# Graph layers on one core: the messages of layer 1 by plain scatter and one-hot sums instead of scatter-adds, and the edge counts built in layer 3

### What does this kernel compute?

```python
diff = pseudo[:, None, :] - mu[None, :, :]
logw = jnp.sum(-0.5 * diff ** 2 / (1e-14 + sigma[None] ** 2), axis=-1)
gaussian = jnp.exp(logw)
msg = x[col] * gaussian                                        # col = dst
out = jax.ops.segment_sum(msg, row, num_segments=x.shape[0])   # row = src
```

### What was edited?

Layer 1 no longer adds rows of equal `src` in masks before it writes. Each message gets a 33rd element, the low seven bits of `src`. A tile's rank among all messages of its group with the same high digit (`src` over 128, 98 values) is computed by one-hot matrices and triangular matmuls, carried from one column group to the next. GpSimd writes the message by a plain indirect scatter to the row of that rank in one of four DRAM areas (groups of 52, 48, 48 and 48 tiles). A group that is complete is read back in units of 24 columns of 128 messages; per column a mask of the low digit (VectorE) and a matmul (TensorE) sum it, a scan with restart flags adds up the pairs of columns of one high digit, and ScalarE stores the running sums. The units of a group run beside the tiles of the next group; the 42 units of the last group run after the last tile. A gather then fetches, for each high digit, its last running sum. The sizes of the groups by digit come from a histogram that the preparation now makes. The areas are cleared by writes of zeros. The building of the edge counts moves wholly to layer 3, two chunks side by side; its mask `ol` is made by one operation per slot instead of one for several.

```diff
+GROUPS = (52, 48, 48, 48)
+UD = 12
+UT = 2 * UD
+NU = 44
+SPAN = 2048
+MW = F + 1
+LATE_UNITS = 42
+HB1, HB2 = 13, 8
...
+                for i, k, s, m_ in sets():
...
+                        for h, (to, n) in enumerate(((tens, HB1), (units_, HB2))):
+                            last = e.tensor_tensor(to[r][0:ST * m_, :, :, :].rearrange("p x j b -> p j x b"),
+                                                   bc(bc(iotab[0:ST * m_, 0:n], 1, HX), 1, CH),
+                                                   bc(digits[i][0:ST * m_, h, :, r * HX:(r + 1) * HX], 3, n), ALU.is_equal)
...
+                        for x in range(HX):
+                            last = e.matmul(pn[:, k, :], tens[r][0:ST * m_, x, :, :].rearrange("p j b -> p (j b)"),
+                                            units_[r][0:ST * m_, x, :, :].rearrange("p j b -> p (j b)"),
+                                            start=(i % 2 == 0 and r == 0 and x == 0), stop=(i % 2 == 1 and r == 1 and x == HX - 1))
...
-            e.tensor_tensor(ol[:, 0:m, :], bc(A["iotal"][:, :], 1, m), bc(kt[:, 0, s:s + m], 2, P), ALU.is_equal)
...
+            for x in range(x1 - x0):
+                e.tensor_scalar(ol[:, x, :], A["iotal"][:, :], kt[:, 0, s + x:s + x + 1], None, ALU.is_equal)
...
-                            e.indirect_dma_start(out=d_acc[i],
-                                                 out_offset=bass.IndirectOffsetOnAxis(ap=ix[k][:, t:t + 1], axis=0),
-                                                 in_=mo[k][:, t * F:(t + 1) * F], in_offset=None, compute_op=ALU.add
-                                                 ).then_inc(S(f"bank{i}"), 16)
...
+                            e.indirect_dma_start(out=d_msg[k],
+                                                 out_offset=bass.IndirectOffsetOnAxis(ap=ix[n][:, t:t + 1], axis=0),
+                                                 in_=ms[n][:, t % CH * ST + t // CH, :], in_offset=None
+                                                 ).then_inc(S(f"mw{n}"), 16)
...
+                    def nodes(h, q0_, q1_):
...
+                        for i in range(q0_, q1_):
+                            last = e.tensor_scalar(node[h][:, i, :], iota[:, :], M[h][:, i, F:F + 1], None, ALU.is_equal)
+                        last.then_inc(S("node"), 1)
...
+                        e.tensor_tensor_scan(acc[h][:, :, :].rearrange("p f x -> p (f x)"), runs[h][:, :],
+                                             part[h][:, :, :].rearrange("p f x -> p (f x)"), 0.0, ALU.mult, ALU.add).then_inc(S("av"), 1)
...
+                        e.tensor_tensor(bucket[k][:, :, :], bc(iota[:, 0:NB], 1, T), bc(hf[:, :], 2, NB), ALU.is_equal
+                                        ).then_inc(S("bk"), 1)
...
-                        for c in range(ST):
-                            e.wait_ge(S("sr"), 1)
-                            e.sem_inc(S("sr"), -1)
-                            e.tensor_tensor(eq[k][:, c * CH:(c + 1) * CH, :], sr[:, :, :],
-                                            bc(sf[k][:, c * CH:(c + 1) * CH], 2, P), ALU.is_equal).then_inc(S("eqd"), 1)
-                        counts(1)
...
+                        e.tensor_tensor(taken[:, :, :], ranked[:, :, :], bucket[k][:, :, :], ALU.mult).then_inc(S("vc"), 1)
...
+                        e.tensor_reduce(place[:, :], taken[:, :, :], axis=X, op=ALU.add).then_inc(S("vc"), 1)
...
+                    def ranks_out(c):
+                        e.wait_ge(S("rk"), 1)
+                        e.sem_inc(S("rk"), -1)
+                        e.activation(ranked[:, c * CH:(c + 1) * CH, :], rank[:, :, :], ACT.Copy).then_inc(S("re"), 1)
...
+                    def below(k, c, begin=None):
+                        e.wait_ge(S("rv"), 1)
+                        e.sem_inc(S("rv"), -1)
+                        so_far = ranked[:, (c - 1) % ST * CH:(c - 1) % ST * CH + CH, :] if begin is None else base[:, begin, :, :]
+                        e.matmul(ranks_, final[:, :], so_far.rearrange("p j b -> p (j b)"), start=True, stop=False)
+                        e.matmul(ranks_, uptob[:, :], of_bucket(k, c), start=False, stop=True).then_inc(S("rk"), 1)
...
+                    def collect(h, q0_, q1_):
...
+                        for i in range(q0_, q1_):
+                            e.matmul(part[h][:, :, 1 + i // 2], node[h][:, i, :], M[h][:, i, 0:F], start=(i % 2 == 0),
+                                     stop=(i % 2 == 1))
...
-                        for t in range(T):
-                            last = e.matmul(pcnt[:, t:t + 1], eqb[:, t, :], halves[:, 0:1], start=True, stop=True)
...
-                        for t in range(T):
-                            last = e.matmul(pm[:, t, :], eq[k][:, t, :], ms[:, t % CH * ST + t // CH, :],
-                                            start=True, stop=True)
...
+                    with e.Fori(0, LATE_UNITS // 2 - 1) as it:
+                        for h in range(2):
+                            unit_nodes(1 - h)
+                            add_up(h)
+                            added(h)
...
-                    over_chunks(e, LATE, chunk)
...
+                    over_pairs(e, chunk)
```

More of the change, by code:

```diff
@@ L36 @@
 BANKS = 4
+GROUPS = (52, 48, 48, 48)
[6 more added lines that the diff above has]
+HB1, HB2 = 13, 8
+for _n in GROUPS:
+    assert (_n * T * P + NB * 255) // 256 <= NU * UD
+assert (GROUPS[-1] * T * P + NB * 255) // 256 <= LATE_UNITS * UD and NU * UT <= SPAN and HB1 * HB2 >= NB
 PB = 16
@@ L425, in gnn_kernel, with sets @@
             none = sb(st, "none", [1, P], I32)
-            byrow = sb(st, "byrow", [NB, P])
-            before = sb(st, "before", [NB, P])
+            byrow, before = hs[0:NB, :], cum[0:NB, :]
             turned = ps(st, "turned", [P, P])
+            stores = (lo_i[:, :].bitcast(BF16), lo[:, :])
+            digits = [stores[i // 6][:, i % 6 * 2 * SW:(i % 6 + 1) * 2 * SW].rearrange("p (h j x) -> p h j x", h=2, j=CH)
+                      for i in range(2 * BANKS)]
+            HX = P // 2
+            tens, units_ = ([of[:, :].bitcast(BF16)[:, CH * HX * x:CH * HX * (x + n)]
+                             .rearrange("p (x j b) -> p x j b", j=CH, b=n) for of in (hi_i, dB)]
+                            for x, n in ((0, HB1), (HB1, HB2)))
+            def sets():
+                for k, n in enumerate(GROUPS):
+                    for i, (s0, m) in enumerate(((0, F), (F, n - F))):
+                        yield 2 * k + i, k, sum(GROUPS[:k]) + s0, m
+            pn = ps(st, "pn", [CH * HB1, BANKS, CH * HB2])
             sA = AG[:, :, :].rearrange("p a f -> p (a f)").bitcast(I32)
@@ L718, in gnn_kernel @@
             pk = [ps(st, f"pk{j}", [P, 3, P]) for j in range(2)]
+            B = HB1 * HB2
+            spread = [sb(st, f"spread{k}", [CH * HB1, CH, HB1, HB2]) for k in range(BANKS)]
+            sums = sb(st, "sums", [P, BANKS, B])
+            sums_i = sb(st, "sums_i", [P, BANKS, B], I32)
+            pairs = sb(st, "pairs", [P, BANKS, B])
+            until = sb(st, "until", [P, BANKS, B])
+            since = sb(st, "since", [P, BANKS, B])
+            some = sb(st, "some", [P, BANKS, B])
+            diag = sb(st, "diag", [NB, BANKS, NB])
+            column = sb(st, "column", [NB, 2, BANKS])
+            order = sb(st, "order", [P, NU, UD + 1])
+            opens = [sb(st, f"opens{k}", [NB, NU * (UD + 1)]) for k in range(2)]
+            same = sb(st, "same", [F, BANKS, NU, UD + 1])
+            pH = [ps(st, f"pH{k}", [P, CH, B]) for k in range(BANKS)]
+            MANY = NU * (UD + 1) // 2
+            pF = [ps(st, f"pF{h}", [F, MANY]) for h in range(2)]
             def blocks_of(i):
@@ L735, in _ @@
                     e.dma_start(subT[:, :], d_sub.rearrange("(p b) -> p b", p=P)).then_inc(S("lt"), 16)
+                    e.wait_ge(S("same"), 1)
+                    e.sem_inc(S("same"), -1)
+                    for k in range(BANKS):
+                        e.dma_start(d_flag[k, :].rearrange("(u f x) -> f u x", f=F, x=UD + 1), same[:, k, :, :]
+                                    ).then_inc(S("ck"), 16)
                     e.wait_ge(S("keys"), NSB)
@@ new lines, in _ @@
+                    for k in range(BANKS):
+                        e.wait_ge(S("pH"), 1)
+                        e.sem_inc(S("pH"), -1)
+                        e.tensor_reduce(sums[:, k, :], pH[k][:, :, :].rearrange("p j b -> p b j"), axis=X, op=ALU.add
+                                        ).then_inc(S("vc"), 1)
+                    done(BANKS)
+                    e.tensor_scalar(sums_i[:, :, :], sums[:, :, :], 255.0, None, ALU.add).then_inc(S("vc"), 1)
+                    done()
+                    e.tensor_scalar(sums_i[:, :, :], sums_i[:, :, :], 8, None, ALU.arith_shift_right).then_inc(S("vc"), 1)
@@ new lines, in _ @@
+                    done()
+                    e.tensor_copy(pairs[:, :, :], sums_i[:, :, :]).then_inc(S("vc"), 1)
+                    done()
+                    for k in range(BANKS):
```

(166 more changed lines are left out.)

715 lines of the change are left out of this document (404 added, 311 removed).

### Where does the old version spend its time?

The page is one execution under the profiler, slowest core; times in us unless marked ns, Lnnn a source line. Parts: engine busy times, 40 slices in busy tenths (PEclk is TensorE's granted clock), DMA queues, the critical chain, the costliest instruction groups (busy, mean ns, idle before and its releaser), DMA issues. The chain is left out here.

```text
span 18469.9 us, 290794 instructions
## 1 busy us (share of the span) xinstructions
PE 12586.8 (68%) x92471; PEld 7194.1 (39%) x92471; DVE 11151.7 (60%) x19689; ACT 3072.5 (17%) x5120; POOL 11856.7 (64%) x10055
## 2 busy tenths in 40 slices
PE   0465555555555558888888864666666666999998
PEld 0344433333333335555555541222222222555554
DVE  2465554444444469999999985333333335667776
ACT  0122222222222211111111110111111110000000
POOL 4788888888888867777777767777777772000000
PEclk6565555555555579999999996777777777999999
DMA  8344444444444442222222224555555553688887
GB/s 316 43 37 39 38 38 39 36 38 37 36 37 37 36 62 64 63 64 64 64 64 64 64 51 58 90 89 88 90 89 88 90 83 115 237 281 279 289 279 257
DMA packets 3778478, 1817.18 MB, mean 98 GB/s; under 512 B 2956641, under 2 KB 3551914, under 8 KB 3758858
## 3 DMA queue, kind: packets, MB, share of 16 engines
q1 hardware_dynamic: 1777244, 1336.91, 26.8%
q0 software_dynamic: 669312, 166.80, 12.0%
q10 hardware_dynamic: 1330864, 300.38, 9.4%
HBM read 1474.43 MB, written 392.90 MB: 101 GB/s over the span
## 5 line engine op out<-in xcount | busy, mean ns | idle before, releaser
L1992 POOL DMA_INDIRECT xg<-d_tab,s_i x3136 | 3298.3, 1052 | 1072.3 <-issue 937.0
L2527 POOL DMA_INDIRECT xg<-d_tab,s_i x3136 | 2994.4, 955 | 958.2 <-issue 903.1
L2247 PE MATMUL pR<-w,H 128*128 128x384 f32 x6272 | 2384.8, 504 | 690.7 <-PEq L2241 690.4
L1394 POOL DMA_INDIRECT d_acc<-AG,ix x1568 | 2470.3, 1575 | 527.2 <-issue 464.1
L1394 POOL DMA_INDIRECT d_acc<-T,ix x1568 | 2463.9, 1571 | 523.1 <-issue 440.6
L2911 PE MATMUL pacc<-nodes,HB 128*32 128x512 fp8e4 x47040 | 2679.2, 381 | 116.2 <-PEq L2955 116.2
L1747 PE MATMUL pm<-ms,eq 128*128 128x32 f32 x6272 | 1365.7, 399 | 921.7 <-PEq L1745 921.6
L2564 DVE TENSOR_TENSOR_SCAN U<-mU,U,up 128x512 f32<-128x512 f32 x392 | 501.5, 1279 | 2385.0 <-DVEq L2563 2380.0
L2911 PEld LDWEIGHTS pacc<-nodes,HB 128*32 128x32 f16 x47040 | 1344.9, 97 | 1323.3 <-issue 159.9
L2247 PEld LDWEIGHTS pR<-w,H 128*128 128x128 f32 x6272 | 1079.1, 192 | 1649.5 <-issue 1238.2
L1747 PEld LDWEIGHTS pm<-ms,eq 128*128 128x128 f32 x6272 | 1343.4, 330 | 965.7 <-issue 965.3
(11 more groups left out here) (336 smaller groups left out, 18178.3 us busy)
## 6 DMA issues: line engine op xcount, KB each, us to landing
packed<-d_A SPq DMA_DIRECT2D x420, 1792.0 KB
row<-d_m SPq DMA_DIRECT2D x1568, 64.0 KB
xg<-d_tab,s_i POOLq DMA_INDIRECT x6272
wrow<-d_w SPq DMA_DIRECT2D x196, 512.0 KB, 5.4
d_scan<-so ACTq DMA_DIRECT2D x392, 256.0 KB
d_A<-stage ACTq DMA_DIRECT2D x97, 784.0 KB, 10.9
d_ea<-in_ea_t ACTq DMA_DIRECT2D x1, 50176.0 KB, 227.5
d_exp<-T ACTq DMA_DIRECT2D x1, 50176.0 KB, 249.8
```

Source lines behind the costliest of these rows:

```text
L1394: e.indirect_dma_start(out=d_acc[i], out_offset=bass.IndirectOffsetOnAxis(ap=ix[k][:, t:t + 1], axis=0), in_=mo[k][:, t * F:(t + 1) * F], ...
L1992: e.indirect_dma_start(out=xg[k][:, t, :], out_offset=None, in_=d_tab, in_offset=bass.IndirectOffsetOnAxis(ap=s_i[n][:, t:t + 1], axis=0)) ...
L2247: last = e.matmul(pR[u % 2][:, j, 0:384], H[k][:, (2 * u + j) * P:(2 * u + j + 1) * P], w2[:, :], start=True, stop=True)
L2527: e.indirect_dma_start(out=xg[n][:, j * ST + c, :], out_offset=None, in_=d_tab, in_offset=bass.IndirectOffsetOnAxis(ap=s_i[d][:, col:col + ...
```

### How fast was the old version?

| | us |
|---|---|
| median of three runs | 18476.6 (18475.83 to 18479.36) |
| the profiled execution, its own time | 18471.83 |
| its span in the trace | 18469.9 |
| VectorE busy in 4000 to 5000 us (layer 1) | 448.56 |
| GpSimd busy in the same stretch | 830.34 |
| TensorE matmuls busy in the same stretch, granted clock | 545.10, 0.54 |
| VectorE busy in 13000 to 14000 us (layer 3) | 370.94 |
| GpSimd busy in the same stretch | 758.29 |
| TensorE matmuls busy in the same stretch, granted clock | 662.52, 0.73 |

### Faster or slower?

The edit cost 0.74% of the run time.

The changed kernel takes 18608.4 us, median of eight runs (18599.9 to 18619.4), against 18475.4 us before: a ratio of 1.0074, with a 95% interval of 1.0063 to 1.0085. It is slower by 0.7%. The spans of the two traces differ by 139.6 us.

| stretch | before, us | after, us | difference |
|---|---|---|---|
| start to the first scatter of layer 1 | 631.5 | 696.1 | +65 |
| first to last scatter, 196 tiles | 5933.5 | 5072.7 | -861 |
| last scatter to the first gather of layer 2 | 84.9 | 572.9 | +488 |
| layer 2, first to last gather | 4293.2 | 4313.1 | +20 |
| to the first gather of layer 3 | 369.3 | 369.3 | 0 |

What follows compares the result with a forecast made beforehand. The prediction took layer 1 as bound by GpSimd's scatter-adds: 5920 us before, less 4410 for the new tiles, less 590 newly exposed or contended, is 920 us saved. Forecast 17560 us, range 17100 to 18150.

Steps and rivals of the forecast that it cites:

- The layer was bound by GpSimd's scatter-adds: Layer 1: two scatter-add groups at 1.89 us each with issue, 30.2 us a tile, 5920 us for 3136.
- A plain scatter at 0.97 us, 20.3 us a tile: Layer 1, GpSimd alone: 1.28 us a scatter with its issue gap, 3980 us in all, 1940 less.
- 23.5 us for a tile that carries a unit: Layer 1, the 132 tiles that also sum a unit: estimated at 23.5 us each.
- 16.5 us a tile: Layer 1, VectorE's busy time: 12 us of new work against 9 removed, on the table's 13.5.
- 1510 us less: Layer 1, all tiles: from 5920 us to 4410.
- 20.5: Layer 1, the 64 tiles that do not sum a unit: estimated at 20.5 us each.
- Late units at 8 us: Layer 1, behind the last tile: 42 units at about 8 us each, 340 us newly exposed.
- 390 were foreseen: Behind layer 1's last tile: late units 340 us and the final gathers 50 us.
- 100 us for the counts in layer 3: Layer 3: moved counts add about 6 us a tile to VectorE's 7.5, under the gathers' 20.2; 100 us allowed for contention.
- The preparation's 100 us: Preparation: the new histogram of digits, 100 us newly exposed.
- strongest way to the other side: Layer 1's rank chain waits, tiles stay at 28 us; layer 3 VectorE- or TensorE-bound at 23; 18900 us; slower 0.11.

### Why was the prediction wrong?

The prediction was 920 us less; the kernel became 133 us slower by the medians of the runs (18475.4 to 18608.4 us) and 140 by the traces. **The main cause is that the work taken off GpSimd was put into TensorE's part of a chain from engine to engine, so that the tiles of layer 1 won 861 us where GpSimd's own pace, reached once those matmuls were made cheap, gave 1476, and that what was exposed or moved elsewhere cost 1000.** By stretch: 861 us won in the tiles, against 488 us behind the last tile, 398 in layer 3, 65 in the preparation and 50 in the rest. Against the forecast the tiles missed 649 us, layer 3 298, the stretch behind the last tile 98 and the rest 50; the preparation came 35 us cheaper. The unit sums are the matmuls that add up the messages of a unit; 132 units run beside tiles, the 42 late ones behind the last tile.

- **The layer was bound by GpSimd's scatter-adds: right.** A scatter-add took 1.57 us, and of 510 us of gaps in 3000 us 431 were issue and 65 waits for an earlier scatter-add; the plain scatter takes 1.08 to 1.12 us.
- **A plain scatter at 0.97 us, 20.3 us a tile: mis-sized.** The price was read in the preparation, where VectorE was busy 7 of 120 us. In the tiles without a unit 707 scatters took 1000 us, 22.6 us a tile, though GpSimd set the pace. The change added two VectorE operations of 1568 elements on two tensors in SBUF, the one-hot of the high digit and its product with the ranks (`taken`), and scatters beside them took up to 2.5 us: counted in the trace, all 353 scatters over 1.2 us in the layer started while one of the two ran. With the unit sums in bf16, replacing the one-hot by single-input operations cut the scatters over 1.2 us from 35 to 15 in 400 us and brought the mean from 1.12 to 1.03 us; the kernel became 156 us slower all the same, because the sixteen operations are longer in the tile's chain. The Trainium skill, "GPSIMD Engine Reference", Key points, says that GpSimd shares its SBUF interfaces with VectorE and contends with operations that have two SBUF inputs; the trace agrees for these two.
- **23.5 us for a tile that carries a unit: this step failed most.** It measured 27.3. The prediction added up VectorE's busy time, 16.5 us a tile, and that came true (1203 us in 73 tiles, 16.4). It mentioned TensorE's 24 f32 matmuls without pricing them: 48 instructions of 0.22 us are 10.5 us, and with the four rank rounds TensorE is busy 20 us with hardly a gap inside a chain that also holds about 6 us of VectorE. The profile before had that price: 3168 instructions of the same shape took 694 us of TensorE, 0.22 each. With those matmuls in bf16 the tile fell to 22.8 us, the tiles' stretch by 615 us and the kernel to 17977 us, 2.8% faster than before the change; a part of this may be the clock's, whose mean rose from 0.50 to 0.62 with that edit. With VectorE's masks shortened by 1.5 us a unit instead, the stretch stayed the same to 2 us. So what the unit added to the pace was TensorE's matmuls and not VectorE's masks. The tiles were to take 1510 us less and took 861 less. Of these 649 us, about (27.3 - 23.5) x 132 = 502 are this and (22.6 - 20.5) x 64 = 134 the scatter's price.
- **The clock.** The prediction did not speak of it. The granted clock was 0.50, the 1.2 GHz level, in all of the layer, though TensorE was busy 77% of the time in the unit tiles, and it was 1.00 in layer 4. A 128x128 f32 weight load took 0.33 us here and 0.19 in layer 2 at 1.00. No run had the f32 unit sums at the higher level, so what that would give was not measured. At 0.50 six bf16 weight loads of the unit sums took 0.35 us together, and the twelve f32 loads for six masks 2.8. The Trainium skill, "TensorE: Matmul & The Clock Gate", Weight-path perf modes, says that the fast weight load is for types other than f32; these times agree.
- **Late units at 8 us: mis-sized.** The 42 units behind the last tile took 10.8 us each, and the stretch behind the last tile grew by 488 us where 390 were foreseen. Two limits coincide: TensorE busy 396 of 400 us, and a ring of load, masks and scan in which a load is requested only after the scan. With the sums in bf16 TensorE was busy a quarter of the time, and a unit still took 10.4 us.
- **100 us for the counts in layer 3: wrong in kind.** The prediction compared an average of some 13.5 us of VectorE a tile with the 20.2 us of the gathers, and the average came true (2649 us in 196 tiles, 13.5 each). But the counts are not spread evenly: the first pairs of chunks have 20 slots (one count matrix product each) in each of 16 steps, two steps to a tile, and the last have 8. In the dense ones the counts, in order with the tile's own work on VectorE and TensorE, hold a tile back (102 gathers between 11,400 and 11,600 us, 31 us for 16), while the last pairs run at GpSimd's pace; 398 us were lost. With the counts capped at 8 slots a step the layer's gathers took 3948 us, the 3949 of before.
- **The preparation's 100 us** were 65.

The prediction's strongest way to the other side was a rank chain that waits at every hand-over, with tiles at 28 us, and layer 3 at 23 us a tile. The numbers came near it: 27.3 us for the tiles with a unit, 22.6 for the others, and 22.2 in layer 3. That is in part luck, for the reason was another: in a unit tile TensorE does not wait between rank rounds, it is busy. Nor do its 18900 us follow from its figures: 28 us for all 196 tiles make about 19080, 28 us for the 132 with a unit about 18600. The prediction took this way for unlikely (0.11 for slower), for it priced the chain by one engine's busy time and left a few microseconds for all the waits. With both causes taken away, bf16 sums and capped counts, layer 3's last gather came 1041 us earlier. That this is so near the error of 1048 us (17560 forecast, 18608 measured) is chance, for the forecast held 100 us for layer 3 and missed 98 behind the last tile. Capping leaves counts out, so this shows where the time went and is not a version to use.

### What carries over to other kernels?

When work is taken off the engine that sets the pace, price the whole round of a tile through every engine in order, and count an f32 matmul as the instructions and the clock that the trace shows in that stage. A moved load is compared with its new stage at its densest part, not on the average. An operation's price holds for what runs beside it: look for the same operation under the load that it will have.

### What was not expected of the hardware?

- TensorE was busy 396 of 400 us with the late units' matmuls and weight loads, and the granted clock stayed at 0.50; in layer 4, busy 200 of 200 us, it was 1.00. A busy TensorE is not by itself one at its full clock.
- With the unit sums in bf16 TensorE was busy less, 989 of 2000 us against 1537, and the mean granted clock of the stretch was higher, 0.62 against 0.50.
- A VectorE operation that reads two SBUF tensors for 1.78 us lengthened a scatter that started beside it from 0.97 us to 2.01 on the mean (353 scatters, counted in the trace of the changed kernel). The 324 scatters that were already running when such an operation started took 0.97 us, and the operation itself took the same 1.78 to 1.79 us whether a scatter was under way or not: only the scatter that starts second is held up. Length alone is not it, for a reduction of 1.78 us with one input left the scatter at 0.97 us. Operations with one input in PSUM, scans and short operations left it at 0.97 to 1.09 us, and a gather of layer 3 took 0.95 us with VectorE busy 67% of the time.
- A mask of 8 elements instead of 128 took 0.15 us instead of 0.21 (243 and 341 us for 1608).
